# The border between attention and experts: the first token block normalised and transposed between the last projections

**Profile.** The page is one execution under the profiler, slowest core; times in us unless marked ns, Lnnn a source line. Parts: engine busy times, 40 slices in busy tenths (PEclk is TensorE's granted clock), DMA queues, the critical chain, the costliest instruction groups (busy, mean ns, idle before and its releaser), DMA issues. The chain is left out here.

```text
span 1753.4 us, 24722 instructions
## 1 busy us (share of the span) xinstructions
PE 1692.5 (97%) x8694; PEld 1110.5 (63%) x8694; DVE 1210.7 (69%) x2250; ACT 821.3 (47%) x1521; POOL 879.3 (50%) x328
## 2 busy tenths in 40 slices
PE   6999999999999999999999999997999999999999
PEld 4888878884444445444544444444777778888777
DVE  6776677668888887888878888775555454443555
ACT  4443332236666654666556666661321355554221
POOL 3221311116766664777736667710514466766542
PEclk9999999999999999999999999999999999999999
DMA  9556759547555552455455554211312488886533
GB/s 325 159 165 194 230 175 221 184 142 196 139 137 149 147 144 54 134 141 149 126 134 135 148 120 109 92 59 41 132 37 106 140 277 262 277 256 226 156 115 96
DMA packets 198603, 273.04 MB, mean 156 GB/s; under 512 B 30968, under 2 KB 128008, under 8 KB 197964
## 3 DMA queue, kind: packets, MB, share of 16 engines
q1 hardware_dynamic: 192928, 254.61, 49.3%
q0 software_dynamic: 5120, 16.78, 2.8%
q10 hardware_dynamic: 432, 0.07, 0.0%
HBM read 198.15 MB, written 106.18 MB: 174 GB/s over the span
## 5 line engine op out<-in xcount | busy, mean ns | idle before, releaser
L1136 ACT ACTIVATE P<-ps 128x512 f32<-128x512 f32 (+1 forms) x832 | 444.2, 596 | 259.4 <-PE ps L997 212.7
L641 DVE TENSOR_REDUCE mp<-ps 128x1 f32<-128x448 f32 x768 | 428.8, 615 | 76.5 <-PE ps L443 76.4
L443 PE MATMUL ps<-Kst,Qst 96*128 96x448 f32 (+1 forms) x1024 | 383.4, 389 | 5.8 <-DVE mp L641 5.6
L1352 POOL TENSOR_TENSOR sacc<-sacc,P 128x2048 f32<-128x2048 f32 x90 | 379.6, 4218 | 13.2 <-ACT P L1136 0.4
L997 PE MATMUL ps<-Qst,Kst 100*128 100x512 f32 (+1 forms) x832 | 322.5, 408 | 8.6 <-ACT P L1136 8.3
L443 PEld LDWEIGHTS ps<-Kst,Qst 96*128 96x128 f32 x1024 | 192.5, 188 | 213.3 <-DVE mp L641 142.2
L952 PE MATMUL ps<-P,Vg 128*32 128x512 f32 (+2 forms) x1664 | 216.0, 603 | 0.4 <-ACT P L1136 0.3
L823 POOL TENSOR_TENSOR cl<-craw,ch 128x1024 fp32r<-128x1024 f32 (+2 forms) x26 | 61.9, 2379 | 284.8 <-ACT ch L550 284.8
L997 PEld LDWEIGHTS ps<-Qst,Kst 100*128 100x128 f32 (+1 forms) x832 | 152.0, 185 | 69.2 <-ACT P L1136 43.5
L49 PE MATMUL ps<-W,ch 128*128 128x512 f32 (+1 forms) x408 | 162.5, 398 | 0.0
L51 PE MATMUL ps<-W,cl 128*128 128x512 f32 (+1 forms) x408 | 159.7, 391 | 0.0
(11 more groups left out here) (241 smaller groups left out, 3086.8 us busy)
## 6 DMA issues: line engine op xcount, KB each, us to landing
gur<-in_w_gate_up SPq DMA_DIRECT2D x23, 1024.0 KB, 7.5
Kst<-KHd SPq DMA_DIRECT2D x56, 320.0 KB, 4.8
Vd<-vf SPq DMA_DIRECT2D x50, 256.0 KB, 2.4
craw<-in_ctxT SPq DMA_DIRECT2D x24, 512.0 KB, 4.5
KHd<-sth SPq DMA_DIRECT2D x24, 512.0 KB, 3.5
KLd<-stl SPq DMA_DIRECT2D x24, 512.0 KB, 4.8
dnr<-in_w_down SPq DMA_DIRECT2D x23, 512.0 KB, 4.0
xg<-Xg SPq DMA_DIRECT2D x23, 512.0 KB, 7.7
```

The lines of the kernel that those rows point to most:

```text
L443: pe.matmul(ps[:, bank, 0:c1 - c0], Qst[G % 3][0:96, j, 128 * qt:128 * qt + 128], Kst[G % 2][0:96, j, c0:c1], start=True, stop=True).then_ ...
L641: dve.reduce_max(out, ps[:, bank, 0:c1 - c0], AX.X).then_inc(d_ra, 1)
L1136: act.activation(P[slot(G, kt)][:m, j, :], ps[:m, 2 + (e - 1) % 3, :], ACT.Exp, scale=SCALE).then_inc(a_exp, 1)
L1352: pool.tensor_tensor(sacc[:, h], (P[slot(G, 0)] if kt == 1 else sacc)[:, h], P[slot(G, kt)][:, h], ALU.add).then_inc(g_sum, 1)
```

**Timings so far.**

- median of 3 runs: 1752.35 us (1751.94 to 1752.84)
- the profiled execution's own time: 1754.72 us
- its span: 1753.4 us
- mean granted TensorE clock: 0.995
- TensorE matmuls busy: 1692.5 us (97% of the span)
- VectorE busy: 1210.7 us (69%)
- ScalarE busy: 821.3 us (47%)
- GpSimd busy: 879.3 us (50%)

**Computes.**

```python
x = x + jnp.tanh(g_xattn[0]) * _L0_xattn_ref(_layernorm(x, axis=-1), ctx_2048, ...)
x = x + jnp.tanh(g_ffn[0]) * _L0_ffn_ref(_layernorm(x, axis=-1), ...)
...
# attention: 16 heads of 32, two softmaxes over the same queries
img_x = attention(q, k_img, v_img)
txt_x = attention(q, k, v)
out = (txt_x + img_x).reshape(B, L, DIM)
return linear(out, o_w, o_b)
...
# experts: 8 with the best 2 for each token, and a shared one
routed = jnp.einsum('te,eth->th', combine, eo)
shared = _silu_and_mul(x @ w_sh_gate_up) @ w_sh_down
return (routed + shared).reshape(orig_shape)
```

**Modification.** The last group's image totals go to bank 5 instead of bank 7, so the text totals stay in bank 7 and VectorE takes their reciprocals from there, without ScalarE's copy. The four last projection tiles use banks 0 and 1 in turn. VectorE normalises token tiles 0 to 3 after the second piece of results, and tiles 4 and 5 at the end. TensorE transposes tiles 0 and 1 after the second projection tile, tile 2 after the third and tile 3 after the fourth. The expert stage no longer does this at its start. The first loads of the expert stage wait for the last totals instead of the last statistics. The buffers of the expert stage are allocated before the attention and in another order; `xn3` becomes `xnA` and `xnB`, `xTh01` and `xTl01` become four buffers.

```diff
+    p12.close()
...
+    p3a = ExitStack()
+
+    sb(p3a, "gap", [128, 8], F32)
...
+    def across_bank(k):
+        return (4, 2, 3, 4, 4, 5, 6, 4)[k] if k < 8 else 6
+
+    def across_before(k):
+
+        return (None, None, None, 0, 3, None, None, 4)[k] if k < 8 else (6 if k == 8 else k - 1)
+
+    def xn_at(k):
+        return (xnA, xnB)[k // 4 % 2][:, k % 4, :]
...
+    LAST_IMAGE = 5
+    TAIL_BANKS = (0, 1, 0, 1)
...
+    def pe_across(k):
+
+        pe.wait_ge(d_xn3, k + 1)
+        if across_before(k) is not None:
+            pe.wait_ge(a_xt, across_before(k) + 1)
+            pe.wait_ge(d_xt, across_before(k) + 1)
+        elif k in (5, 6):
+            pe.wait_ge(d_last, 24)
+        for g in range(4):
+            ins = pe.transpose(ps[:, across_bank(k), 128 * g:128 * g + 128], xn_at(k)[:, 128 * g:128 * g + 128], ident[:])
+        ins.then_inc(p_xt, 1)
...
-            pe_heads(7, lambda j: ones[p0:p1_, :], P[slot(G, kt)], p0, p1_, first, last).then_inc(p_tot, 1)
+            pe_heads(7 if G < NG - 1 else LAST_IMAGE, lambda j: ones[p0:p1_, :], P[slot(G, kt)], p0, p1_, first, last).then_inc(p_tot, 1)
...
-            pe.wait_ge(a_txt, 2 * G + 2)
+            if G < NG - 1:
+                pe.wait_ge(a_txt, 2 * G + 2)
+            else:
+                pe.wait_ge(d_ra, ra)
...
-        for t in range(4):
+        def project_last(t):
+            nonlocal ra
             pe.wait_ge(a_ath, NG + t)
             pe.wait_ge(d_last, 4 * t + 12)
-            pe_project_tile(NB - 1, t, ra_bank())
+            pe.wait_ge(d_ra, ra - min(t, 1))
+            pe_project_tile(NB - 1, t, TAIL_BANKS[t])
             ra += 1
+
+        pe.wait_ge(a_exp, exp_no(NG - 1, 12, 3))
+        project_last(0)
+        project_last(1)
+        pe_across(0)
+        pe_across(1)
+        project_last(2)
+        pe_across(2)
+        project_last(3)
+        pe_across(3)
...
+    def act_across(k):
+        act.wait_ge(p_xt, k + 1)
+        v = ps[:, across_bank(k), :].rearrange("p (g s) -> p g s", g=4)
+        act.activation(xTh[k // 4][:, :, 128 * (k % 4):128 * (k % 4) + 128], v, ACT.Copy).then_inc(a_xt, 1)
...
-            if kt == 0 and G:
+            if kt == 0 and 0 < G < NG:
...
+        def split_last(t):
             cs = slice(128 * t, 128 * t + 128)
             act.wait_ge(d_last, 4 * t + 11)
             act.activation(a_high(NG - 1)[:, cs], oi[:, cs], ACT.Copy).then_inc(a_ath, 1)
+
+        for t in range(3):
+            split_last(t)
+        act_across(0)
+        act_across(1)
+        split_last(3)
+        act_across(2)
+        act_across(3)
...
+    def normed(k):
+        if k >= 8:
+            dve.wait_ge(s_scat[(k - 8) // 4], 128)
+        dve.tensor_scalar(xn_at(k), acc[:, k, :], st3[:, k, 6:7], st3[:, k, 10:11], ALU.subtract, ALU.mult).then_inc(d_xn3, 1)
+
+    def dve_across(k):
+        dve.wait_ge(a_xt, k + 1)
+        v = ps[:, across_bank(k), :].rearrange("p (g s) -> p g s", g=4)
+        cs = slice(128 * (k % 4), 128 * (k % 4) + 128)
+        dve.tensor_sub(xTl[k // 4][:, :, cs], v, xTh[k // 4][:, :, cs].bitcast(F32)).then_inc(d_xt, 1)
...
-        dve.wait_ge(a_txt, 2 * G + 2)
-        for t in range(4):
+
+        def results_of_last(t):
             cs = slice(128 * t, 128 * t + 128)
-            dve.reciprocal(rt[:, cs], rt[:, cs]).then_inc(d_last, 1)
-        dve.wait_ge(d_last, 4)
-        for t in range(4):
-            cs = slice(128 * t, 128 * t + 128)
-            dve.tensor_tensor(ot[:, cs], ot[:, cs], rt[:, cs], ALU.mult).then_inc(d_last, 1)
-        for b in range(NB - 1):
-            inverse_root(b)
-        dve.wait_ge(d_last, 8)
-        dve.wait_ge(p_pv, pv_no(G, 12))
-        dve.wait_ge(p_tot, 5 * G + IMAGE_TOTAL)
-        dve.wait_ge(g_atl, G)
-        dve.wait_ge(a_ath, G)
-        for t in range(4):
-            cs = slice(128 * t, 128 * t + 128)
-            dve.reciprocal(rt[:, cs], ps[:, 7, cs]).then_inc(d_last, 1)
+            dve.reciprocal(rt[:, cs], ps[:, LAST_IMAGE, cs]).then_inc(d_last, 1)
             dve.wait_ge(d_last, 4 * t + 9)
             dve.tensor_tensor(oi[:, cs], ps[:, 6, cs], rt[:, cs], ALU.mult).then_inc(d_last, 1)
             dve.wait_ge(d_last, 4 * t + 10)
             dve.tensor_tensor(oi[:, cs], oi[:, cs], ot[:, cs], ALU.add).then_inc(d_last, 1)
             dve.wait_ge(a_ath, NG + t)
             dve.tensor_tensor(a_low(NG - 1)[:, cs], oi[:, cs], a_high(NG - 1)[:, cs].bitcast(F32), ALU.subtract).then_inc(d_last, 1)
-            if t:
-                dve_project_tile(NB - 1, t - 1, ra, BANKS_RA[(ra - 65) % 3])
-                ra += 1
-        dve_project_tile(NB - 1, 3, ra, BANKS_RA[(ra - 65) % 3])
+
+        def project_last(t):
+            dve_project_tile(NB - 1, t, ra + t, TAIL_BANKS[t])
+
+        dve.wait_ge(a_txt, 2 * G + 1)
+        dve.wait_ge(p_tot, 5 * G + TEXT_TOTAL)
+        for t in range(4):
+            cs = slice(128 * t, 128 * t + 128)
+            dve.reciprocal(rt[:, cs], ps[:, 7, cs]).then_inc(d_last, 1)
+        dve.wait_ge(d_last, 4)
+        for t in range(4):
+            cs = slice(128 * t, 128 * t + 128)
+            dve.tensor_tensor(ot[:, cs], ot[:, cs], rt[:, cs], ALU.mult).then_inc(d_last, 1)
+        dve.wait_ge(d_last, 8)
+        dve.wait_ge(p_pv, pv_no(G, 12))
+        dve.wait_ge(p_tot, 5 * G + IMAGE_TOTAL)
+        dve.wait_ge(g_atl, G)
+        dve.wait_ge(a_ath, G)
+        results_of_last(0)
+        results_of_last(1)
+        for b in range(NB - 1):
+            inverse_root(b)
+        dve.wait_ge(d_rs, 6)
+        for k in range(4):
+            normed(k)
+        project_last(0)
+        results_of_last(2)
+        project_last(1)
+        results_of_last(3)
+        for k in range(3):
+            dve_across(k)
+        project_last(2)
+        dve_across(3)
+        project_last(3)
         variance(NB - 1)
         inverse_root(NB - 1)
+        normed(4)
+        normed(5)
...
-        sp.wait_ge(d_rs, 8)
-        sp.wait_ge(g_atl, 15)
+        sp.wait_ge(p_tot, 5 * (NG - 1) + IMAGE_TOTAL)
+        sp.wait_ge(p_pv, pv_no(NG - 1, 12))
+        sp.wait_ge(a_early, 3)
+        sp.wait_ge(d_early, 3)
...
-        pe.wait_ge(d_rs, 8)
-
-        def across(k):
-            pe.wait_ge(d_xn3, k + 1)
-            if across_before(k) >= 0:
-                pe.wait_ge(a_xt, across_before(k) + 1)
-                pe.wait_ge(d_xt, across_before(k) + 1)
-            for g in range(4):
-                ins = pe.transpose(ps[:, across_bank(k), 128 * g:128 * g + 128], xn3[:, k % 8, 128 * g:128 * g + 128], ident[:])
-            ins.then_inc(p_xt, 1)
...
+            if z == 0 and i < 2:
+                pe.wait_ge(d_ra, LAST_RA + 3 + i)
...
-        for k in range(4):
-            across(k)
...
-        normed(0)
-        normed(1)
-        for k in range(4):
-            across(k)
...
-                        across(k)
+                        if k in (4, 5, 8, 9, 12, 13):
+                            normed(k + 2)
+                        dve_across(k)
```

More of the change, by code:

```diff
@@ L851, in program @@
     early = Vg[0][:, 0:8, :].rearrange("p a b -> p (a b)").rearrange("p (k n) -> p k n", k=2)
+    p3 = ExitStack()
+    guh.append(sb(p3, "guh1", [128, 4, 512], F32R)[:])
+    gul.append(sb(p3, "gul1", [128, 4, 512], F32R)[:])
+    dnh.append(sb(p3, "dnh1", [128, 2, 512], F32R)[:])
+    dnl.append(sb(p3, "dnl1", [128, 2, 512], F32R)[:])
+    gur = [sb(p3, "gur0", [128, 4, 512], F32)]
+    dnr = [sb(p3, "dnr0", [128, 2, 512], F32)]
+    ah = [Qst[0][:, 0:2, :], Qst[0][:, 2:4, :]]
+    al = [sb(p3, f"al{i}", [128, 2, 512], F32R) for i in range(2)]
@@ new lines, in program @@
+    sg = sb(p3, "sg", [128, 2, 512], F32)
+    af = sb(p3, "af", [128, 2, 512], F32)
+    gtr = sb(p3, "gtr", [128, 4, NE], F32)
+    gth = sb(p3, "gth", [128, 4, NE], F32R)
+    gtl = sb(p3, "gtl", [128, 4, NE], F32R)
+    cst = sb(p3, "cst", [128, 384], F32)
+    lg = sb(p3, "lg", [128, NT, NE], F32)
+    lm = sb(p3, "lm", [128, NT, NE], F32)
+    li = sb(p3, "li", [128, NT, NE], U32)
+    ixf = sb(p3, "ixf", [128, NT, 2], F32)
+    hot = sb(p3, "hot", [128, 4, 2, NE], F32)
+    both = sb(p3, "both", [128, 4, NE], F32)
@@ new lines, in program @@
+    run = sb(p3, "run", [128, NT + 1, NE], F32)
+    rank = sb(p3, "rank", [128, 4, NE], F32)
+    posf = sb(p3, "posf", [128, NT, 2], F32)
+    pos = sb(p3, "pos", [128, NT, 2], U32)
+    ypos = sb(p3, "ypos", [128, NT, 2], U32)
+    shift = sb(p3, "shift", [128, NE], F32)
+    wt = sb(p3, "wt", [128, NT, 6], F32)
+    tab = sb(p3, "tab", [128, 6, NBLK], F32)
+    tabw = sb(p3, "tabw", [128, NBLK, NE], F32)
+    row_e = sb(p3, "row_e", [1, NBLK], U32)
+    row_r = sb(p3, "row_r", [1, NBLK], U32)
@@ new lines, in program @@
+    xTh23 = sb(p3, "xTh23", [128, 2, 4, 512], F32R)
+    xTl23 = sb(p3, "xTl23", [128, 2, 4, 512], F32R)
+    UPPER, ONES = cst[:, 0:128], cst[:, 128:256]
+    IOTA, EBASE, STEPS = cst[:, 256:264], cst[:, 264:272], cst[:, 272:280]
+    BELOW = cst[:, 280:344].rearrange("p (e f) -> p e f", e=NE)
```

(46 more changed lines are left out.)

**Effect.** The edit hardly moved the run time (-0.29%).

| | before | after |
|---|---|---|
| median | 1752.14 us of 8 (1750.89 to 1756.87) | 1747.76 us of 8 (1744.71 to 1751.43) |
| ratio | | 0.9971, 95% interval 0.9961 to 0.998 |
| profiled execution, its own time | 1754.72 us | 1748.76 us |
| its span | 1753.4 us | 1747.5 us |

The change gains 4.4 us, a quarter of a per cent. The prediction was 1744.2 us with a range of 1741.5 to 1748.5: the time lies inside, but the gain is about half of the forecast 8.2 us.

The account below looks back on a forecast made before the run. Between attention and experts TensorE was taken to wait on VectorE. Gains of 7.1 us (6.5 plus the earlier tile) and 1.2 for the clock, less a few tenths, made 8.2 us: 1744.2 us, range 1741.5 to 1748.5.

Parts of the forecast that it names:

- The text totals read from their bank, 0.5 us, and the last tile 0.6 us earlier: Before the projections: VectorE's reciprocals skip ScalarE's copy, first tile some 0.5 us earlier, last about 0.6 us, at 1204.5.
- From the last tile to the first expert matmul 5.0 us instead of 11.5: Start of last projection tile to first expert matmul: 5.0 us instead of 11.5; gain 6.5 us, 7.1 with the earlier tile.
- The clock, 1.6 us counted at three quarters: Where the experts begin: with one idle time of 1.5 us left, the clock mostly stays up; 1.6 us, counted as 1.2.
- The experts keep TensorE at nine tenths, so the gain should last to the end, less a few tenths: In the experts, after the border: TensorE is nine tenths busy, so the gain lasts to the end, less a few tenths.
- The strongest way to be slower: VectorE's queue holds the last two result blocks, each slips a tile, clock falls twice more: about 1756 us; slower overall: 0.03.
- the list of rivals: Only one way to end slower was spelled out, about 1756 us; chances: within 0.2% 0.09, slower 0.03.

**Why the time fell by half of what was forecast.**

**Main cause.** The kernel is faster because the first token block is normalised, transposed and split while TensorE works on the last projections, instead of behind them. With only that put back, everything else kept, the kernel took 1754.04 us, against 1747.83 with it and 1753.05 before, on the same chip. The border, from the last text totals to the twelfth expert matmul, went from 36.55 to 27.96 us: 8.6 us. The kernel shows only 4.4 us of it. Runs with one wait added put the rest down to a place in the experts where VectorE and GpSimd block each other once, which costs more in the changed kernel. With the wait that keeps them apart (GpSimd takes the low part of one set of down weights only when VectorE's subtraction is done) the changed kernel took 1743.3 and 1743.8 us in two sets of executions, 0.9949 and 0.9944 of before; with the same wait the kernel before took 1752.1, 0.9994 (0.9984 to 1.0003). By these medians the change is worth 8.3 us apart from that meeting. That the wait brings the gain back is shown; that all of it is lost at that place is not, as the traces show only 0.7 to 2.1 us more lost there than before.

**The text totals read from their bank, 0.5 us, and the last tile 0.6 us earlier: right.** The first projection tile started 8.55 us behind the totals before and 8.07 after, the last 20.88 and 20.40. The reciprocals were forecast slightly slower per element when read from the bank; the four took 3.39 us both ways. Four normalisations took 1.92 us in VectorE's queue and fitted in its wait for the first tile, of which 0.49 us is left.

**From the last tile to the first expert matmul 5.0 us instead of 11.5: right.** It is 4.92. One set of transposes (0.60), one copy (0.60) and one difference (0.69) remain.

**The clock, 1.6 us counted at three quarters: right in kind, slightly low.** The granted clock of the ten microseconds in which the experts began went from 0.84 to 1.00, and the first twelve matmuls took 2.64 instead of 4.18 us from start to start. That idle time is what lowers it was shown apart: with the idle times of the kernel before filled with useless matmuls, the twelve took 2.60 us. The whole kernel with them took 0.9994 of before (0.9985 to 1.0003), which does not resolve 1.5 us.

**"The experts keep TensorE at nine tenths, so the gain should last to the end, less a few tenths": this step failed.** A busy share of nine tenths says that TensorE waits little. It does not say that the waits stay as long when the order of two other engines shifts. Before, VectorE's subtraction took 1.60 us instead of 0.69 since GpSimd was in the middle of a subtraction, and TensorE waited 1.45 us. (In the trace with the useless matmuls, which has the old buffers, it took 2.10, with the same wait of 1.44: how long it takes depends on when VectorE starts, what it costs on when GpSimd ends.) After, it took 2.80, in all three traces that have the changed buffers and not the added wait, TensorE waited 2.1 us, and in two of the three the clock fell behind it. Counted from where VectorE writes the positions of the last token block, the gate-and-up matmuls behind the meeting came after 16.9 us before the change and 15.5 there with the added wait: the meeting cost 1.4 us. In the changed kernel they came after 18.8 and 18.9 us (in one trace with the move and one with it undone), after 17.4 without the fall of the clock, and after 15.3 with the added wait: it cost about 3.5 us with the fall and 2.1 without. Keeping the two apart was worth 4.5 us in the changed kernel and 0.7 (not told from zero) in the one before.

**The clock of whole executions.** The mean granted clock of each execution says more of where the rest went. The 20 executions of the changed kernel have 0.991 to 0.996, and the slow ones are mostly those with the low clock: 1744.7 and 1745.1 us at 0.996, 1750.8 at 0.991. All ten with the added wait have 0.995 or 0.996. Among executions at 0.995 or above the mean is 1746.5 us for the changed kernel (9 of 20), 1743.7 with the wait (10), 1752.1 for the kernel before (19 of 46) and 1751.2 with the wait (4 of 12): there the change is worth 5.6 us without the wait and 7.4 with it. So part of what the medians put down to the meeting is falls of the clock. Not all of them lie behind the meeting: in one trace of the changed kernel a fall 200 us ahead of it, in the attention, made the text totals 3 us late. Why all ten with the wait are free of low clocks is not shown.

**Where the longer meeting comes from.** The rows give a chain, read and not tested. GpSimd issues eight scatters ahead of its subtraction. Before, the fifth started at 1352.86, 0.06 us ahead of a subtraction of VectorE, and took 0.96 us. After, VectorE's started first, by 0.06 us (1344.01 against 1344.07), and the issue took 1.47. This half microsecond makes GpSimd's own subtraction late, and the next one of VectorE ends late with it. The order is the same in all traces: VectorE first and 1.47 or 1.48 us in the five of the changed buffers, GpSimd first and 0.96 in the three of the old ones. VectorE came sooner since the 48 matmuls in between took 10.99 us instead of 11.20. It is so too with the move undone, so it goes with the buffers, banks or loads and not with the move; which of them, and why the matmuls are 2% quicker, stays open.

The Trainium skill, page "SBUF — State Buffer", section "Who interferes with whom", says that a VectorE instruction with two inputs in SBUF contends with a GpSimd instruction that reads SBUF, that the port pair they share is an exclusive lock, and that the order of issue decides which of the two blocks. The traces agree for the two subtractions: 0.69 us alone, 2.80 us when it started 0.16 us behind GpSimd's 2.39.

**The strongest way to be slower**, both last result blocks slipping by a tile, did not come: the last tile started 0.48 us earlier. What was not in the list of rivals was a loss far behind the border.

Not explained: the part of the 4.5 us that the added wait gains beyond the 2.1 to 3.5 seen at the meeting. The spread, 2.3 us in the ten executions with the wait (1742.7 to 1745.0) and 6.7 in the 20 of the changed kernel (1744.7 to 1751.4), goes with the mean clock as told above. Nor is it explained why, of the two profiled executions with the wait, the one with the change lost 1.3 us again ahead of the meeting: most of it, 1.1 us, lies behind the wait of 3.3 to 3.5 us in which TensorE stands while VectorE works out the routes of the last token block, and the half clock lasted longer behind it.

**What to carry to other kernels.**

When a stage is made to start earlier, list the places behind it where VectorE reads two SBUF operands while GpSimd works on SBUF, and look at how long the VectorE instruction takes there beside its usual time: here TensorE waited 2.1 us instead of 1.45 in the traces in which VectorE had come a tenth of a microsecond sooner. One semaphore that orders the two can be worth as much as the change itself: here 4.5 us beside 4.4. Compare the executions by their mean granted clock too, before a difference of medians is put down to one place. And work whose inputs are long known belongs in the gaps of the stage before, in the queue of the engine that waits there: that removes its own time and keeps TensorE's clock up.

**What the runs showed of the hardware that was not expected.**

- The granted clock fell to 0.55 in a stretch in which TensorE was busy throughout, behind one in which it was busy 8.76 us of 10 with no single wait over 0.32 us. It made the text totals 3 us late, in one trace of eight; in another execution of the same program the stretch before was as busy (8.77 us) and the clock stayed at 1.00. Two other traces show a single stretch at 0.83 elsewhere in the attention, with TensorE busy 9.80 and 9.17 us of it. Long idle times are not the only thing that lets it fall.
- After one and the same idle time of about 4 us ahead of the projections, the half clock held for 6 matmuls in three traces of the changed kernel, with and without the added wait, and for 12 in another, and for 13 in the kernel with the move undone: 0.9 us of difference between executions from one place.
- The issue of the fifth indirect scatter of the last token block on GpSimd took 0.96 us, and 1.47 or 1.48 when a VectorE instruction with two SBUF inputs had started 0.05 or 0.06 us before it (five traces of five). Where the issue was already under way, by 0.05 or 0.06 us, it was not lengthened (three of three). It is not the only thing that lengthens one: the first scatter of the first block took 1.18 us in all eight traces, with VectorE idle at its start.
